# A softplus series by a shifted square on ScalarE and one VectorE step, in place of a copy and two steps

## The edit

The series e - e²/2 + e³/3 was evaluated as ((e/3 - 1/2)·e + 1)·e: one ACT copy with a scale and two DVE steps. Now ACT makes (√(1/3)·e - 0.25/√(1/3))², which is e²/3 - e/2 + 3/16, and one DVE step adds 13/16 and multiplies by e. The three remaining DVE parts stand behind units 17, 18, 19 (first half) and 22, 23, 24 (second half), where four stood behind 17 to 20 and 21 to 24. The first quad's own second half loses its part at unit 8, and the copy and the last step move from 7 and 8 to 6 and 7.

```diff
-SERIES = [(-1.0) ** (k + 1) / k for k in range(3, 0, -1)]
+ROOT = math.sqrt(1.0 / 3.0)
+LEFT, REST = -0.25 / ROOT, 1.0 - 3.0 / 16.0
...
+            pool.memset(left[:], LEFT).then_inc(consts, 1)
...
-                    act.wait_ge(series_step, 2 * (r - 1))
+                    act.wait_ge(series_step, r - 1)
...
-                act.activation(du[:, q % 2, half(gp)], tmp[:, half(gp)], ACT.Copy, scale=SERIES[0]).then_inc(third_ready, 1)
+                act.activation(du[:, q % 2, half(gp)], tmp[:, half(gp)], ACT.Square, scale=ROOT,
+                               bias=left[:]).then_inc(square_ready, 1)
...
-                if part < 2:
-                    dve.wait_ge(third_ready, r + 1)
-                    if part:
-                        dve.wait_ge(series_step, 2 * r + part)
-                    dve.scalar_tensor_tensor(out=series, in0=series, scalar=SERIES[part + 1], in1=e,
+                if part == 0:
+                    dve.wait_ge(square_ready, r + 1)
+                    dve.scalar_tensor_tensor(out=series, in0=series, scalar=REST, in1=e,
                                              op0=ALU.add, op1=ALU.mult).then_inc(series_step, 1)
-                elif part == 2:
-                    dve.wait_ge(series_step, 2 * (r + 1))
+                elif part == 1:
+                    dve.wait_ge(series_step, r + 1)
...
-            softplus_parts = {17: (0, 0), 18: (0, 1), 19: (0, 2), 20: (0, 3), 21: (1, 0), 22: (1, 1), 23: (1, 2), 24: (1, 3)}
-            first_parts = {3: 0, 6: 1, 7: 2, 8: 3}
+            softplus_parts = {17: (0, 0), 18: (0, 1), 19: (0, 2), 22: (1, 0), 23: (1, 1), 24: (1, 2)}
+            first_parts = {3: 0, 6: 1, 7: 2}
...
-            for part in range(4):
+            for part in range(3):
                 softplus(0, 0, part)
```

More of the change, by code:

```diff
@@ L14 @@
+import math
 from contextlib import ExitStack
@@ L310, in stage_a @@
         limit = sb("limit", [P, 1])
+        left = sb("left", [P, 1])
         diag = sb("diag", [P, G, P])
@@ L336, in stage_a @@
         bc_loaded = [sem(f"bc_loaded{i}") for i in range(CHUNKS)]
-        abs_ready, exp_ready, third_ready, log_ready, small_ready = (
-            sem("abs_ready"), sem("exp_ready"), sem("third_ready"), sem("log_ready"), sem("small_ready"))
+        abs_ready, exp_ready, square_ready, log_ready, small_ready = (
+            sem("abs_ready"), sem("exp_ready"), sem("square_ready"), sem("log_ready"), sem("small_ready"))
         series_step, log_patched = sem("series_step"), sem("log_patched")
@@ L598, in softplus_exp, with softplus_square @@
                 act.activation(tmp[:, half(gp)], tmp[:, half(gp)], ACT.Exp, scale=-1.0).then_inc(exp_ready, 1)
-            def softplus_third(q, gp):
+            def softplus_square(q, gp):
                 act.wait_ge(exp_ready, 2 * q + gp + 1)
@@ L637, in _ @@
             act.preload_act_table_set("silu_and_others")
-            act.wait_ge(consts, 3)
+            act.wait_ge(consts, 4)
             for j in range(G):
@@ L645, in _ @@
                 copy_v(0, g)
-            for part in (softplus_exp, softplus_third, softplus_log, softplus_small):
+            for part in (softplus_exp, softplus_square, softplus_log, softplus_small):
                 part(0, 0)
             softplus_exp(0, 1)
-            softplus_third(0, 1)
+            softplus_square(0, 1)
             act.wait_ge(decay_ready, 1)
@@ L684, in _ @@
                     if at in (15, 20):
-                        softplus_third(q + 1, (15, 20).index(at))
+                        softplus_square(q + 1, (15, 20).index(at))
                     if at in (16, 21):
```

## The computation

```python
xs, z = jnp.split(xz, 2, axis=-1)
xs = silu(causal_conv4(xs) + conv_b)
dt, Bm, Cm = jnp.split(xs @ w_xproj.T, [64, 80], axis=-1)
delta = jax.nn.softplus(dt @ w_dt.T + b_dt)      # 512 channels
A = -jnp.exp(A_log)                              # 512 channels x 16 states
# per token: h = exp(delta*A)*h + delta*u*B ; y = sum over states of h*C
```

## The kernel as it stood

| What | Before |
| --- | --- |
| median of three runs (lowest to highest) | 1238.41 us (1237.25 to 1239.38) |
| the profiled execution | 1238.37 us, span 1236.7 us |
| busy over the span: PE, DVE, POOL, ACT | 932.8, 767.8, 588.6, 541.9 us |
| busy from 100 to 150 us: DVE, POOL, PE, ACT | 48.46, 41.92, 35.94, 26.96 us |
| series steps on DVE (L740) | 16, 27.1 us in all; 959 ns the shortest, 983 ns the median, 3426 ns the longest |
| predicated copy on DVE (L746) | 8, 20.4 us in all |
| last softplus step on DVE (L749) | 8, 12.7 us in all |

### One profiled run, no edit

The page is one execution under the profiler, slowest core; times in us unless marked ns, Lnnn a source line. Parts: engine busy times, 40 slices in busy tenths (PEclk is TensorE's granted clock), DMA queues, the critical chain, the costliest instruction groups (busy, mean ns, idle before and its releaser), DMA issues. The chain is left out here.

```text
span 1236.7 us, 19156 instructions
## 1 busy us (share of the span) xinstructions
PE 932.8 (75%) x5658; PEld 671.5 (54%) x5659; DVE 767.8 (62%) x1517; ACT 541.9 (44%) x1400; POOL 588.6 (48%) x324
## 2 busy tenths in 40 slices
PE   6577678768867778698898998987303999999920
PEld 2233344334333434477677777776302999999920
DVE  3589979989898886377687877877410111111136
ACT  3456436643843552365555656655100332232211
POOL 0678897797879895122222322221065222232145
PEclk9699889989988888799999999999556999999975
DMA  3920220041035001757657667570462111111123
GB/s 110 344 72 26 109 93 2 18 180 41 2 132 170 1 27 55 177 135 168 164 127 180 149 157 174 138 176 33 156 212 63 35 37 35 38 38 34 34 62 106
DMA packets 94002, 124.00 MB, mean 100 GB/s; under 512 B 27652, under 2 KB 85400, under 8 KB 93832
## 3 DMA queue, kind: packets, MB, share of 16 engines
q1 hardware_dynamic: 83928, 112.35, 32.0%
q0 software_dynamic: 4096, 6.57, 1.9%
q10 hardware_dynamic: 5936, 4.57, 1.1%
HBM read 94.71 MB, written 28.75 MB: 100 GB/s over the span
## 5 line engine op out<-in xcount | busy, mean ns | idle before, releaser
L891 PE MATMUL y_ps<-hb,ident 128*128 128x400 f32 x512 | 224.4, 576 | 110.9 <-POOL hb L516 105.2
L508 POOL TENSOR_TENSOR hb<-w,Bs 128x1600 f32<-128x1600 f32 x64 | 230.5, 3602 | 44.0 <-DVE w L791 40.2
L891 PEld LDWEIGHTS y_ps<-hb,ident 128*128 128x128 f32 x512 | 102.2, 212 | 219.8 <-POOL hb L516 142.0
L633 ACT ACTIVATE dA<-w,decay 128x400 f32<-128x400 f32 x256 | 142.0, 587 | 158.6 <-DVE hb L765 109.0
L1211 ACT ACTIVATE prob<-prob,nmx 100x361 f32<-100x361 f32 x256 | 150.6, 589 | 120.4 <-DVE nmx L1298 120.4
L1779 ACT ACTIVATE hT<-hT_ps,b1c 128x128 f32<-128x128 f32 x256 | 69.7, 383 | 222.8 <-PE hT_ps L1962 222.8
L1285 DVE CUSTOM_DVE_ANT_0 prob<-s_ps,early 100x361 f32<-100x361 f32 x256 | 126.1, 530 | 53.0 <-PE s_ps L1425 49.4
L516 POOL TENSOR_TENSOR hb<-hb,Cs 128x800 f32<-128x800 f32 x64 | 129.5, 2024 | 61.8 <-DVE hb L757 61.8
L1161 POOL TENSOR_SCALAR qm<-q,early 128x800 fp32r<-128x800 f32 x32 | 72.7, 2284 | 157.5 <-DMA q<-q_parts 137.3
L1752 POOL COPY early<-w 128x2048 f32 x32 | 60.5, 1893 | 159.7 <-PE hT_ps L1962 159.7
L1962 PEld LDWEIGHTS hT_ps<-scratch,early 128*128 128x128 f32 x1024 | 120.8, 194 | 3.5 <-issue 1.9
(11 more groups left out here) (229 smaller groups left out, 1314.8 us busy)
## 6 DMA issues: line engine op xcount, KB each, us to landing
k<-k_parts SPq DMA_DIRECT2D x128, 180.5 KB, 4.3
Bs<-bc_rows SPq DMA_DIRECT2D x16, 800.0 KB, 4.4
Cs<-bc_rows SPq DMA_DIRECT2D x16, 800.0 KB, 6.3
k_parts<-k_sb SPq DMA_DIRECT2D x64, 180.5 KB, 2.4
w<-in_L_ffn_W SPq DMA_DIRECT2D x16, 512.0 KB, 6.7
w<-in_L_ffn_W SPq DMA_DIRECT2D x8, 1024.0 KB, 12.5
q<-q_parts SPq DMA_DIRECT2D x64, 100.0 KB, 5.8
early<-in_ctxT SPq DMA_DIRECT2D x16, 361.0 KB, 6.3
```

Of the source, the lines that this page charges most:

```text
L508: pool.tensor_tensor(hb[:, V % HB_RING:V % HB_RING + 2], du[:, q % 2, half(gp)].unsqueeze(1).to_broadcast(shape), Bs[:, n:n + 2].unsqueeze ...
L633: ins = act.activation(dA[V % 2][:, i * QT:(i + 1) * QT], delta[:, q % 2, g], ACT.Exp, scale=decay[:, g, n:n + 1])
L891: ins = pe.matmul(y_ps[i][:, 0:QT], ident[:], hb[:, V % HB_RING, i], start=False, stop=(n == STATES - 1))
```

## Timing with the edit

Run time stayed within half a per cent, down by 0.49%.

| What | Before | After |
| --- | --- | --- |
| median (lowest to highest), 7 runs each | 1237.52 us (1235.53 to 1239.43) | 1232.34 us (1227.38 to 1235.31) |
| ratio, 95% interval | | 0.9951 [0.9929, 0.9973] |
| the profiled execution, its span | 1238.37 us, 1236.7 us | 1235.31 us, 1233.6 us |
| DVE busy over the span | 767.8 us | 752.6 us |
| series steps on DVE | 16, 27.1 us | 8, 14.0 us |

The kernel became faster by 0.49%, which is 6.1 us of 1237.52 us (3.3 to 8.8 us by the interval); this ratio is that of the means, and the medians lie 5.2 us apart.

What follows compares the result with a forecast made beforehand. DVE was taken to set the pace (busy 70.13 of 75 us, POOL 63.98). Three passes' 10.7 us and about 1 us at unit 8 made 11.7 us, counted as 10 us for waits: 1228.4 us, range 1223.5 to 1235.5 us.

Steps and rivals of the forecast that it cites:

- the sum: Whole kernel: 10.7 us from three passes and about 1 us at unit 8, 11.7 us before waits at the quads' ends.
- the second and third passes: Second and third quads: 0.95 us behind unit 20 and 2.90 us behind unit 21 go, about 3.7 us with overlaps off.
- the last step, moved behind unit 19: First half of the softplus: it waits for the same POOL product as the copy did, so unit 20 starts as before.
- behind an odd unit: A softplus step there stands still until POOL's long product ends: 2.90 us at 241.40, where alone it takes 0.95 us.
- the first pass: First quad: 0.95 and 3.43 us go, but POOL's own work limits the gain to about 3.3 us.
- its way to slower: Copy one unit earlier waits for ACT's logarithm and mask; about 5.4 us a pass, kernel about 1244 us; slower: chance 0.04.
- 1 us at unit 8 of the first quad: First quad's second half: it saves about 1 us at unit 8.
- The prologue, counted at nothing: Prologue's first half: perhaps no saving, since ACT's logarithm and mask run beside it.
- I count 10 us: Quads' ends: some of the 11.7 us may go to waits there, so 10 us are counted.
- ACT's Square: On ACT, in the series: it should cost what the copy did.

## Review

### Why the prediction was right in direction and mechanism, and too high in size

Forecast were 1228.4 us, 1223.5 to 1235.5 us and a gain of 10 us; measured were 1232.34 us and a gain of 6.1 us (ratio 0.9951 [0.9929, 0.9973]). A pass, here, is units 17 to 24 of a quad, into which the next quad's softplus is woven; there are three, and what one gains is read from its profile, from the scan of unit 17 to that of unit 25. That the time lies in the range is owed to the passes, where the sum held but for 2 us of the first, and in part to luck and the range's width of 12 us: what was lost and gained behind the scan layer was in no term of the sum.

**The main cause of the gain.** In the second and third passes DVE spends 12.4 us in the softplus parts where it spent 16.3 us (in the first 12.8 and 13.6 us, in two profiles, where it was 17.2 us), so the scans that POOL waits for come earlier: 8.7 and 10.7 us in all three passes by the two profiles. Two things do it together: one step fewer, and no step behind unit 21, where it used to stand still until POOL's long product ended. With a step put back behind unit 21 and as few steps as now, the second and third passes gained 1.33 and 1.32 us and the time was 0.9991 of before [0.9963, 1.002]; with no step behind unit 21 in the kernel before, but two behind unit 22 and so none fewer, these passes gained 0.01 and -0.01 us; with both they gained 3.71 and 3.73 us.

**Right: the second and third passes.** The prediction said 3.7 us each, from a step of 2.90 us behind unit 21 and one of 0.95 us behind unit 20. Two profiles after show 3.71 to 3.73 us, all of it there by unit 22's scan. It was right that the last step, moved behind unit 19, waits for POOL's product as the copy had done there: it took 3.42 us, and nothing was gained up to that point. Only the words "behind an odd unit" were too narrow: behind unit 24 the last step took 2.64 us before and 2.61 us after in the second quad, while a POOL product of 4.17 and 4.15 us ran.

A page of the Trainium skill bears on this: "SBUF — State Buffer", section "SBUF: two separate sides", says that a VectorE operation with two SBUF inputs and a GpSimd operation that reads SBUF contend for a shared pair of ports, that the one that starts first holds it for its whole instruction, and that the other one blocks. The traces agree: in the changed kernel the last step behind unit 19 began at 231.68 us, while POOL's product with B ran, and ended at 235.10, after that product had ended at 234.26. They agree in the other direction too: POOL's product with C takes 1.89 us alone and 2.55 us where a 0.96 us step began just ahead of it.

**Wrong in size: the first pass.** The prediction counted 3.3 us, since POOL's own work would limit the gain. One profile gave 3.29 us that way: the scan of unit 22 came 4.3 us earlier, and behind it POOL worked without a gap and left 3.3 us. The other gave 1.23 us: DVE, early at the copy behind unit 23, waited 3.01 us for ACT's mask, which sat behind a copy of a product of PE; PE's granted clock was 0.50 there in the profile of 1.23 us and 1.00 in that of 3.29 us. With logarithm and mask issued earlier on ACT, and PE just as slow, the wait was gone and the pass gave 3.25 us. The prediction had named a wait for the mask as its way to slower, but at the copy behind unit 18, where no profile shows one; DVE's earlier arrival made the wait possible at the other copy (with a step put back behind unit 21, and PE as slow, it was still 0.99 us).

**Wrong: 1 us at unit 8 of the first quad.** The prediction counted 1 us for the step that goes there. DVE gained 0.9 us (a lead of 1.21 us at unit 9, up from 0.33 us) and lost it by unit 11 (0.30 us), where the scan waited 4.55 us for ACT, which had been at two table loads of 1.28 us and the SiLUs; before, that wait was 3.62 us. The scan of unit 11, before and after:

```profile
93.27 1.83 DVE L757 TENSOR_TENSOR_SCAN dA<-dA,hb 128x800 f32<-128x800 f32 x1 [3.62 <-ACT dA L633]
...
92.97 1.83 DVE L760 TENSOR_TENSOR_SCAN dA<-dA,hb 128x800 f32<-128x800 f32 x1 [4.55 <-ACT dA L638]
```

The prologue, counted at nothing, led by 0.9 us at the first scan and by 0.32 us at unit 4; in the other profile of the changed kernel it was 2.3 and 2.5 us, and in two variants with the same prologue the first scan came 1.4 and 1.3 us later than before, so this lead is not shown to be the change's.

**Wrong: the step "I count 10 us".** It took 1.7 us off a sum of 11.7 us for waits at the quads' ends. The loss was elsewhere: from one pass's end to the next one's start the lead changed by -1.07 and 0.85 us in the first profile, and by 0.00 and 0.01 us in the second. In the first profile the passes' 8.7 us made a lead of 7.6 us at the last scan, 9.3 us at the first of the attention layer's 256 score groups (one for each head and sequence), and 4.0 us at group 240. In the attention layer PE waits at the sequences' borders for a load of the contexts; behind waits of 2.66 and 2.06 us the next four matmuls took 2.62 and 2.77 us, at a granted clock of 0.53 and 0.50, where they took 1.48 us behind the waits of 1.31 and 0.40 us in the kernel before. The first of these in the changed kernel:

```profile
535.73 2.62 PE L1413 MATMUL misc_b<-early 128*128 128x361 f32 x4 [2.66 <-DMA early<-in_ctxT]
```

The kernel before, run again without any change, lost 3.5 us at that border, so losses of this size come without the change. So do leads: that execution was 3.2 us ahead of the first profile of before at the last scan, 4.8 us at the first score group and 3.4 us at group 240.

**Still open.** Two profiles of the changed kernel show 8.7 and 10.7 us gained in the passes, and its two measurements (ratios 0.9951 and, on another chip, 0.9964) say 6.1 us (3.3 to 8.8) and 4.5 us (1.4 to 7.6). The first pass's 2.1 us explain a part in executions that lose them. For the rest, the attention layer, from the first score group to group 240, took 346.6 and 345.2 us in the changed kernel, 341.3 and 342.6 us in the kernel before, but 340.4, 339.8 and 345.5 us in three variants that hold the change too (a step put back behind unit 21, the mask earlier, the last step behind unit 20). Chance by execution fits that, but two profiles of each can't settle it.

**Small terms.** ACT's Square took 0.95 us, the copy with a scale 0.86 us; in the changed kernel no step on DVE waited for it. A wait only showed with the step put back behind unit 21, where DVE waited 0.63 us for it.

### What to carry to other kernels

When two engines block each other for whole instructions, a step costs its own time plus what is left of the other engine's instruction at that place in the program: read both timelines side by side and add up what the whole group of steps takes, since a step that is only moved can take the standing still with it (16.23 us for 16.33) while a step that is removed together with its standing place does not. When an engine gets early to a place, look at what else it needs there: here it met a mask issued behind an unrelated copy, and moving two instructions on ACT gave that pass its 2 us back. And where executions of one kernel spread by 8 us, a gain of 10 us has to be read from the stage that it was made in, and expected at the end with less certainty.

### What the runs showed of the hardware that was not expected

TensorE's clock differed between executions at one place of one kernel. In the first pass of the changed kernel, four matmuls took 3.04 us after 3.42 us of idleness in one execution and 3.04 us after 3.52 us in the variant with the earlier mask, but 1.61 us after 3.63 us in another. The granted clock was 0.50 in the first two, the lower of its two levels (1.2 and 2.4 GHz), and 1.00 in the third; in the first, the lower one made ACT's mask late. Nor did the longer wait go with the lower clock: four matmuls of the attention layer took 2.62 us (granted clock 0.53) behind a wait of 2.66 us for a load in the changed kernel, and 1.48 us (0.99) behind one of 2.84 us at the same border in the kernel before with slot 21 emptied.

A predicated copy behaves like the step with two SBUF inputs: 1.02 us alone, 3.49 us while POOL's long product ran. The scans, which take one input from PSUM, took 1.80 to 1.83 us whether POOL ran or not.
